# A cross-attention layer with a gated feed-forward: the first stage's loads, first normalisation and weight splits arranged anew

**Profile.** How to read it: one execution, slowest core, us unless ns; L and a number is a source line. 1 busy time by engine, 2 the same in 40 slices (tenths; PEclk the granted TensorE clock), 3 DMA queues, 4 the chain that set the end, 5 groups by cost and what they waited for, 6 DMA issues and landing times.

```text
span 551.4 us, 7561 instructions
## 1 busy us (share of the span) xinstructions
PE 530.0 (96%) x3032; PEld 503.4 (91%) x3032; DVE 330.0 (60%) x551; ACT 221.3 (40%) x387; POOL 102.7 (19%) x95
## 2 busy tenths in 40 slices
PE   7599999999999999998999999998999999999996
PEld 6499999988988788998899999997999999999996
DVE  3783479783588997777675344268494355432225
ACT  2364551455488885165417053304514322220200
POOL 1600151013012225232920000005430000000000
PEclk9799999999999999998999999999999999999999
DMA  8732232020569972532222220102210024010003
GB/s 220 276 147 79 58 126 77 1 107 1 184 217 328 315 240 87 122 112 77 77 77 76 77 77 26 52 0 75 80 76 1 0 77 154 5 73 1 0 1 119
DMA packets 18373, 53.75 MB, mean 97 GB/s; under 512 B 1570, under 2 KB 2370, under 8 KB 15778
## 3 DMA queue, kind: packets, MB, share of 16 engines
q1 hardware_dynamic: 18338, 53.27, 28.9%
HBM read 51.63 MB, written 1.64 MB: 97 GB/s over the span
## 4 chain that ended last, share of the span: by engine, by line
PE 79%; DVE 9%; DMA 6%; issue 2%; ACT 1%; POOL 1%; SPq 1%; DVEq 0%; ACTq 0%
PE ps L538 20%; PE ps L540 20%; PE ps L539 20%; DMA WR<-wts_in 3%; PE ps L582 2%; DMA OR<-wvo_in 2%; PE ps L700 2%; PE ps L702 2%; PE ps L701 2%; PE ps L560 2%; PE ps L728 1%; PE ps L726 1%; PE ps L727 1%; DMA ctR<-ctxt_in 1%; DVE tok L1209 1%
## 5 line engine op out<-in xcount | busy, mean ns | idle before, releaser
L538 PE MATMUL ps<-XH,WH 128*128 128x400 f32 x352 | 122.3, 348 | 1.9 <-DVE XL L1225 1.8
L540 PE MATMUL ps<-XH,WL 128*128 128x400 f32 x352 | 121.5, 345 | 0.0
L539 PE MATMUL ps<-XL,WH 128*128 128x400 f32 x352 | 121.4, 345 | 0.0
L538 PE MATMUL ps<-AH,WH 128*128 128x400 f32 x288 | 101.4, 352 | 4.5 <-DVE AL L1142 4.3
L540 PE MATMUL ps<-AH,WL 128*128 128x400 f32 x288 | 100.5, 349 | 0.0
L539 PE MATMUL ps<-AL,WH 128*128 128x400 f32 x288 | 100.3, 348 | 0.0
L454 POOL TENSOR_TENSOR WL<-WR,WH 128x512 fp32r<-128x512 f32 x40 | 55.1, 1407 | 80.8 <-ACT WH L872 80.8
L538 PEld LDWEIGHTS ps<-XH,WH 128*128 128x128 f32 x352 | 66.1, 188 | 3.4 <-DVE XL L1225 2.4
L539 PEld LDWEIGHTS ps<-XL,WH 128*128 128x128 f32 x352 | 66.1, 188 | 0.0
L540 PEld LDWEIGHTS ps<-XH,WL 128*128 128x128 f32 x352 | 66.2, 188 | 0.0
L538 PEld LDWEIGHTS ps<-AH,WH 128*128 128x128 f32 x288 | 54.9, 191 | 6.5 <-DVE AL L1142 6.1
(11 more groups left out here) (189 smaller groups left out, 848.7 us busy)
## 6 DMA issues: line engine op xcount, KB each, us to landing
WR<-wts_in SPq DMA_DIRECT2D x20, 1024.0 KB, 4.8
ctR<-ctxt_in SPq DMA_DIRECT2D x16, 722.0 KB, 5.8
cnR<-ctxn_in SPq DMA_DIRECT2D x16, 512.0 KB, 5.9
cnR<-ctxn_in SPq DMA_DIRECT2D x8, 256.0 KB
tok<-x_in SPq DMA_DIRECT2D x4, 400.0 KB
tok<-x_in SPq DMA_DIRECT2D x1, 1600.0 KB
cnR<-ctxn_in SPq DMA_DIRECT2D x8, 160.0 KB
VR<-wvo_in SPq DMA_DIRECT2D x4, 256.0 KB, 7.3
```

Of the source, the lines that this page charges most:

```text
L538: pe.matmul(dst, wh, half(mh, h, k), start=(k == 0), stop=False)
L539: pe.matmul(dst, wh, half(ml, h, k), start=False, stop=False)
L540: mm = pe.matmul(dst, wl, half(mh, h, k), start=False, stop=(k == KC - 1))
```

**Old kernel.**

- time, median of 3 runs: 553.06 us (553.04 to 560.08)
- time of the profiled execution: 553.16 us
- its span in the trace: 551.4 us
- PE busy: 530.0 us (96%)
- DVE busy: 330.0 us (60%)
- ACT busy: 221.3 us (40%)
- POOL busy: 102.7 us (19%)
- mean granted TensorE clock, as a share of full speed: 0.982

**Task.**

```python
def attend(tgt, memory):                      # self-attention, cross-attention, feed-forward
    q, k, v = (tgt @ w.T + b for w, b in in_proj)
    sa = (softmax(q @ k.T / sqrt(512)) @ v) @ out_proj_w.T + out_proj_b
    x = ln(tgt + sa, g1, be1)
    k2, v2 = memory @ wk.T + bk, memory @ wv.T + bv
    x = ln(x + softmax((x @ wq.T + bq) @ k2.T / sqrt(512)) @ v2, g2, be2)
    return ln(x + relu(x @ w1.T + b1) @ w2.T + b2, g3, be3)

x = x + attend(layernorm(x), ctx_1024)
h = layernorm(x)
gate = top_two_weights(h @ Wg)                # their sum, one number for each token
out = x + gate * (relu(h @ ffn_w1) @ ffn_w2)  # every expert has the same weights
```

**Change tried.**

- The input is loaded in 96 rows (`TA`) and 4 rows apart: four transfers of 96 rows by two sequences, two of 4 rows by four sequences. The constants come last in the first group of transfers, and the second weight block ahead of the first context load.
- The first normalisation (`normalise(0, h)`) is done by DVE for two of four sequences and by ACT for the other two, as the later ones already were, and ACT's now stands after the split of chunk 2 of the projections.
- The low parts of the output projection's chunks are dealt to DVE (0, 2) and POOL (1, 3) in turn, instead of 0, 1 to DVE and 2, 3 to POOL. Of the first weight block DVE now makes the low parts 2 and 3, POOL 0 and 1.
- The first transposes wait for all four sequences and go feature chunk by feature chunk.

```diff
         @block.sync
             def load_x(i):
-                sp.dma_start(tok[:, 2 * i:2 * i + 2, :], x[2 * i:2 * i + 2].rearrange("b t d -> t b d")
+                sp.dma_start(tok[0:TA, 2 * i:2 * i + 2, :], x[2 * i:2 * i + 2, 0:TA].rearrange("b t d -> t b d")
                              ).then_inc(x_loaded[i], 16)
+            def load_x_tail(h):
+                bs = slice(HB * h, HB * (h + 1))
+                sp.dma_start(tok[TA:T, bs, :], x[bs, TA:T].rearrange("b t d -> t b d")).then_inc(x_tail[h], 16)
...
             load_vo(0)
             load_vo(1)
+            load_x_tail(0)
             load_x(0)
             load_x(1)
-            sp.dma_start(cst[:, :], consts).then_inc(consts_loaded, 16)
             load_vo(2)
             load_vo(3)
             sp.dma_start(WR[:, 0:2, :], wts[0, :, 0:2, :]).then_inc(w0_loaded, 16)
             sp.dma_start(WR[:, 2:KC, :], wts[0, :, 2:KC, :]).then_inc(weights_loaded, 16)
+            load_x_tail(1)
             load_x(2)
             load_x(3)
+            sp.dma_start(cst[:, :], consts).then_inc(consts_loaded, 16)
...
+            load_weights(U_K)
             load_ct(0)
-            load_weights(U_K)
...
         @block.gpsimd
-            split_o(2)
+            split_o(1)
             inverse_deviation(0, 0)
             split_o(3)
-            split_weights(U_Q)
+            split_weights(U_Q, range(KC // 2))
             inverse_deviation(1, 1)
...
         @block.tensor
             def to_features(i, h, tiles):
-                if i == 0 and h == 0:
-                    for j in range(HB):
-                        pe.wait_ge(tok_ready, j + 1)
-                        for k in range(KC):
...
-                    return
                 pe.wait_ge(tok_ready, 8 * i + HB * (h + 1))
                 if i == 0 and h == 1:
                     pe.wait_ge(vo_low, KC)
+                first = 0 if i == 0 and h == 0 else 4
                 for k in range(KC):
                     for j in range(HB):
-                        mm = pe.transpose(ps[:, 4 + k, j * T:(j + 1) * T], tiles[:, j, k * P:(k + 1) * P],
+                        mm = pe.transpose(ps[:, first + k, j * T:(j + 1) * T], tiles[:, j, k * P:(k + 1) * P],
                                           ident[0:T, 0:T])
                     mm.then_inc(to_feat, 1)
...
             def combine_weights(k):
                 pe.wait_ge(v_low, k + 1)
-                if k < 2:
-                    pe.wait_ge(o_low, k + 1)
+                if k % 2 == 0:
+                    pe.wait_ge(o_low, k // 2 + 1)
                 else:
-                    pe.wait_ge(o_low_pool, k - 1)
+                    pe.wait_ge(o_low_pool, k // 2 + 1)
...
         @block.scalar
-            split_vo(0)
-            split_vo(1)
+            for k in range(KC):
+                split_vo(k)
+                if k == 2:
+                    normalise(0, 0, tiles[0])
+            split_weights(U_Q, 0)
+            split_weights(U_Q, 1)
+            norm_features(0, 0)
+            split_weights(U_Q, 2)
+            split_weights(U_Q, 3)
+            for e in range(KC):
+                act.wait_ge(vo_made, e + 1)
+                act.activation(WH[SLOT[U_VO]][:, e, :], ps[:, 4 + e, :], ACT.Copy).then_inc(vo_high, 1)
             act.wait_ge(consts_loaded, 16)
             act.activation(wgS[:, :, 0:NE], cst[:, C_WG:C_ALL].rearrange("p (k e) -> p k e", k=KC),
                            ACT.Copy).then_inc(small_high, 1)
-            split_vo(2)
-            split_vo(3)
-            for k in range(KC):
-                split_weights(U_Q, k)
-            norm_features(0, 0)
-            for e in range(KC):
-                act.wait_ge(vo_made, e + 1)
-                act.activation(WH[SLOT[U_VO]][:, e, :], ps[:, 4 + e, :], ACT.Copy).then_inc(vo_high, 1)
+            normalise(0, 1, tiles[1])
             unit(U_Q, 0)
...
         @block.vector
             def normalise(i, h, dst):
                 dve.wait_ge(rstd_ready, {0: h, 1: 2 + h, 2: 4 + h, 3: 7 + 2 * h}[i] + 1)
-                if i:
-                    cols = slice(HB * h, HB * (h + 1))
-                    dve.scalar_tensor_tensor(out=nmr[:, cols], in0=mv[:, cols, 0], scalar=-1.0, in1=rstd[:, cols],
-                                             op0=ALU.mult, op1=ALU.mult).then_inc(nmr_ready, 1)
-                for j in range(HB // 2 if i else HB):
+                cols = slice(HB * h, HB * (h + 1))
+                dve.scalar_tensor_tensor(out=nmr[:, cols], in0=mv[:, cols, 0], scalar=-1.0, in1=rstd[:, cols],
+                                         op0=ALU.mult, op1=ALU.mult).then_inc(nmr_ready, 1)
+                for j in range(HB // 2):
...
-            for k in range(2):
-                split_v(k)
+            def split_o(k):
                 dve.wait_ge(o_high, k + 1)
                 dve.tensor_tensor(OL[:, k, :], OR[:, k, :], raw(OH[:, k, :]), ALU.subtract).then_inc(o_low, 1)
+            split_v(0)
+            split_o(0)
+            split_v(1)
             statistics(0, None)
             split_v(2)
+            split_o(2)
+            normalise(0, 0, tiles[0])
             split_v(3)
-            normalise(0, 0, tiles[0])
             norm_features(0, 0)
+            for k in range(KC // 2, KC):
+                dve.wait_ge(w_high, k + 1)
+                dve.tensor_tensor(WL[SLOT[U_Q]][:, k, :], WR[:, k, :], raw(WH[SLOT[U_Q]][:, k, :]),
+                                  ALU.subtract).then_inc(w0_low, 1)
```

More of the change, by code:

```diff
@@ L27 @@
 NF = FF // D
+TA = T // 16 * 16
 EPS = 1e-5
@@ L218, in build @@
         x_loaded = [sem("x_loaded%d" % i) for i in range(4)]
+        x_tail = [sem("x_tail0"), sem("x_tail1")]
         vo_loaded = [sem("vo_loaded%d" % k) for k in range(KC)]
@@ L235, in build @@
         w_low_pool = sem("w_low_pool")
+        w0_low = sem("w0_low")
         v_high, v_low = sem("v_high"), sem("v_low")
@@ L290, in wait_w_low @@
             here = n in POOL_UNITS
-            before = sum((m in POOL_UNITS) == here for m in LOADED[:LOADED.index(n)])
-            eng.wait_ge(w_low_pool if here else w_low, KC * before + k + 1)
+            before = KC * sum((m in POOL_UNITS) == here for m in LOADED[:LOADED.index(n)])
+            if n == U_Q and k >= KC // 2:
+                eng.wait_ge(w0_low, k - KC // 2 + 1)
+                return
+            if here and n != U_Q:
+                before -= KC // 2
+            eng.wait_ge(w_low_pool if here else w_low, before + k + 1)
         def wait_cn_low(eng, b, i):
@@ L361, in load_weights @@
                 wait_w_low(sp, LOADED[i - 1], KC - 1)
+                if LOADED[i - 1] == U_Q:
+                    wait_w_low(sp, U_Q, KC // 2 - 1)
                 if n == S_CK:
@@ L913, in normalise @@
             def normalise(i, h, dst):
-                act.wait_ge(nmr_ready, 2 * (i - 1) + h + 1)
+                act.wait_ge(nmr_ready, 2 * i + h + 1)
                 for j in range(HB // 2, HB):
                     b = HB * h + j
-                    src = tok[:, b, :] if i == 3 else ps[0:T, 4 + j, :]
+                    src = tok[:, b, :] if i in (0, 3) else ps[0:T, 4 + j, :]
                     act.activation(dst[:, j, :], src, ACT.Identity, bias=nmr[:, b:b + 1],
@@ L1187, in statistics @@
                             dve.wait_ge(x_loaded[b // 2], 16)
+                        if j == 0:
+                            dve.wait_ge(x_tail[h], 16)
                         st = dve.bn_stats(bnst[:, b, :], tok[:, b, :])
```

**After the run.** Change in run time: -1.4%.

The changed kernel takes 546.69 us (545.29 to 554.79, 4 executions), the kernel before 556.19 us (553.04 to 560.08, 4 executions beside it). One of the four and two of the four were in a slower state, which these medians include and the ratio leaves out. The ratio is 0.9855, with a 95% interval of 0.9814 to 0.9897. The span fell from 551.4 to 543.5 us, by 7.9.

The account below looks back on a forecast made before the run. PE was taken to bound the kernel after the first stage: 9.5 us gained at the query product minus 2 given back is 7.5 us, so 545.5 us, range 541.5 to 549.5.

Parts of the forecast that it names:

- The ceiling of 4.3 + 2.7 + 4.0 = 11.0 us: Before 31.3 us, PE loses 4.3 us waiting for projection chunk 2, 2.7 for normalised input, 4.0 to low clock.
- The normalisation some 4 us shorter: First stage, 18.7 to 25.1 us: four steps on DVE become two beside two on ACT, some 4 us shorter.
- Projection chunk 2 about 3 us earlier, by the loads: First loads: even transfers and constants out of the way bring projection chunk 2 about 3 us earlier.
- The clock stays up, worth 4.0 us: PE from 17.0 to 31.3 us: with short gaps the clock, 0.66 before, probably stays up; 4.0 us were lost.
- 9.5 us for the query product, then some 2 given back: Query product starts near 22 instead of 31.3 us; then PE waits some 2 us for transposes and key weights.
- All carried to the end: After the first stage: the net 7.5 us carries wholly to the end, since PE bounds the rest.

Follow-up runs that it names:

- run 18: Not a follow-up run: in "PE had run 18 products of one column each", run is a verb and 18 counts the products.

**Why the prediction was right, and where its reasons failed.**

**The main cause.** The kernel became faster mainly because GpSimd no longer runs its subtractions while VectorE normalises the first four sequences. In the kernel before, one VectorE instruction that takes 0.54 us alone took 6.42, behind five GpSimd subtractions in a row. With GpSimd held back there by a single wait, and nothing else changed, all four took 0.54 us, the first self-attention scores came 5.3 us earlier (53.69 instead of 59.03; the whole change brings 51.57), and the ratio was 0.9906. With two spare subtractions put back on GpSimd in the changed kernel, a VectorE subtraction took 4.00 us instead of 0.68, and the scores came 5.6 us later. The rest of the gain, some 2.2 us, is the loads'. The Trainium skill, "SBUF — State Buffer", "Who interferes with whom", says that VectorE in a two-port mode (`tensor_scalar` can enter it), or with two inputs in SBUF against GpSimd's reads, and GpSimd exclude each other for a whole instruction. That VectorE's stands still agrees; that it stood through five instructions of the other and not one (6.42 us against 1.24 to 1.29 each) goes beyond the page.

**What keeps GpSimd away in the changed kernel.** The prediction has no word on GpSimd here. No wait was put in for it: it idles from 14.98 to 17.85 us because its next subtraction needs the high part of projection chunk 3, which ScalarE makes behind its two normalisations. By the timeline it was the new place of ScalarE's work that cleared the way, and not the work that it took over. No run takes the sharing out and leaves GpSimd free.

**The time.** 545.5 us with 541.5 to 549.5 was forecast, 546.69 measured, the ratio 0.9855: right.

**The ceiling of 4.3 + 2.7 + 4.0 = 11.0 us (PE's wait for projection chunk 2, its wait for the normalised input, the low clock).** As a count of what PE loses ahead of the query product the sum holds, and 9.2 of it came: chunk 2's products begin 2.2 us earlier (14.82 instead of 17.04) and take 2.6 us less at full clock, the wait of 2.7 is gone, and the way from the transposes to the query product is 1.7 shorter. But the terms aren't independent. In the kernel before, chunk 2's products were done 2.7 us ahead of the normalised input, so the first wait was not what held the transposes up: with it still 4.0 us long, holding GpSimd back alone brought 5.3 of the 7.5 us at the first scores. Only once the input is in time does chunk 2 decide. That an earlier chunk 2 alone would have brought nothing follows from the trace; no run tried it.

**The normalisation some 4 us shorter, because two steps go to ScalarE.** The size is near (18.70 to 25.13 became 15.09 to 16.73, or 4.8 us), the reason wrong: I read 7.78 us for four as four long instructions. Their minimum, median and maximum (535, 536, 6416 ns) say that one stood still. With the first half wholly on VectorE and GpSimd held back, the query product started at 22.04 us, with sharing at 22.13. That this term came out near the forecast was luck: the sharing helped by keeping GpSimd away, which I hadn't counted on.

**Projection chunk 2 about 3 us earlier, by the loads.** 1.7 us (14.40 to 12.72). With the loads of before in the changed kernel, the query product starts 2.8 us later (chunk 2's products begin 1.6 us later and then run at a clock of 0.50), and the first scores come 2.2 us later. The two input pairs were 2.6 us apart in 100 rows (10.44 and 13.02, the starts of their statistics) and 1.4 in 96 (10.09 and 11.48). The Trainium skill, "DMA: Bandwidth & Descriptors", "Why a DMA increments its semaphore by 16 and not by 1", says that a transfer of 100 partitions runs on 10 of the 16 DMA engines and one of 96 on all 16; the traces agree in the direction, and don't show how many engines moved them.

**The clock stays up, worth 4.0 us.** It stayed at 1.00. What that was worth depends on what else is late. With GpSimd held back in the kernel before, the clock came up behind chunk 2's products, and the way from the transposes to the query product took 4.17 us instead of 6.16: 2.0. The rest of the low clock lay in chunk 2's products, which in the kernel before nothing waited for, and which in the changed kernel the transposes follow at once. With PE kept busy through its wait for chunk 2 as well, the clock was 1.00 throughout and the first scores came only 0.35 us earlier still, since PE then waited 0.7 us for chunk 3 and 0.4 for the first weights, both behind the held-back GpSimd.

**9.5 us for the query product, then some 2 given back.** 9.2 and 1.7 (7.5 at the first scores). The reason was the one given: ScalarE normalises ahead of evacuating the query product and splitting the key weights. With the second half on VectorE alone, 1.05 of the 1.7 us came back; the rest stays open.

**All carried to the end.** 7.9 us at the end against 7.5 at the first scores. In between the two traces differ by granted clock in other places: 0.50 from 96 to 98 us in the changed kernel alone, 0.83 from 250 to 260 and from 380 to 390 in the kernel before alone. The changed kernel with the loads of before has such a fall too (0.59 and 0.56 between 98 and 102), the two with one half's normalisation on VectorE alone have none there. No run here ties these to the change, so that the 7.5 us came through to the end nearly unchanged may in part be luck.

**What to carry to other kernels.**

Where one engine's row shows a mean far above that of its kind, read the minimum and maximum before sharing the work out: a single instruction that stands still calls for moving the other engine's work, and one wait on GpSimd brought 5.3 of the 7.5 us here. When work is dealt anew, look at what the new order holds back on a third engine: here that was the gain. Keep GpSimd's long runs out of the time in which VectorE works on the path from SBUF to SBUF. And a wait of the bottleneck engine is only worth its length if its next input is there in time: waits that hide behind one another have to be taken away together.

**What the runs showed of the hardware that I had not expected.**

- A VectorE instruction can stand still through a whole gapless run of GpSimd's, not just one instruction: 6.42 us behind five, 4.00 us with two spare ones. In the profile it counts as busy. In the second case it had begun about 1 us before the spare ones; why it didn't finish ahead of them, as in the changed kernel (0.68 us from 13.99, beside the same `rstd`), stays open.
- VectorE's subtractions with one input in PSUM didn't mind: with GpSimd held back in the kernel before, the four that make the low part of the transposed input took 2.02 us in all from 23.68 on while GpSimd subtracted without a gap (22.32 to 27.37), and 2.01 to 2.02 us beside an idle GpSimd.
- PE's wait of 2.9 us for chunk 2 with the old loads was followed by a clock of 0.50, as the 4.3 us before; behind the changed kernel's wait of 1.1 us it stayed at 1.00. But it also fell to 0.50 from 96 to 98 us in the changed kernel, with PE busy 2.00 of 2.00 us from 84 us on. Just before, from 93.95 to 95.94 us, PE had run 18 products of one column each; with GpSimd held back in the kernel before it ran the same ones and the clock stayed at 1.00, so the cause is open.
